# One ring of fourteen slots, with the scan in place, for a ring of six and a ring of eight, in a Mamba and mixing block on 8 cores

**Trace summary.** The page is one execution under the profiler, slowest core; times in us unless marked ns, Lnnn a source line. Parts: engine busy times, 40 slices in busy tenths (PEclk is TensorE's granted clock), DMA queues, the critical chain, the costliest instruction groups (busy, mean ns, idle before and its releaser), DMA issues. The chain is left out here.

```text
span 652.4 us, 6453 instructions; the slowest of 8 cores (644.0 to 652.4 us)
## 1 busy us (share of the span) xinstructions
PE 468.8 (72%) x1860; PEld 293.1 (45%) x1860; DVE 542.8 (83%) x1178; ACT 331.8 (51%) x539; POOL 380.2 (58%) x169
## 2 busy tenths in 40 slices
PE   0495799999699969879976667884689989440004
PEld 0273577775566646545533333443444444440003
DVE  5794866543979699689997799999999977799997
ACT  2411232225668968968888679894444521240002
POOL 0544514300989869749999399998777800088000
PEclk9999799999799989889999699997698888565557
DMA  8996411301523322123266144565044310000001
GB/s 238 329 341 191 150 65 65 98 0 56 173 65 129 105 76 80 64 69 125 76 231 251 39 177 178 190 212 227 22 141 145 113 65 0 1 2 1 1 1 65
DMA packets 25397, 74.26 MB, mean 114 GB/s; under 512 B 4034, under 2 KB 4418, under 8 KB 24274
## 3 DMA queue, kind: packets, MB, share of 16 engines
q1 hardware_dynamic: 25362, 73.85, 33.4%
HBM read 72.76 MB, written 1.08 MB: 113 GB/s over the span
## 5 line engine op out<-in xcount | busy, mean ns | idle before, releaser
L833 POOL TENSOR_TENSOR vy<-u_sb,bbc 128x1024 f32<-128x1024 f32 x128 | 303.5, 2400 | 92.1 <-DVE hring L984 51.9
L984 DVE TENSOR_TENSOR_SCAN hring<-bank_pair,vy 128x512 f32<-128x512 f32 x256 | 293.0, 1202 | 27.5 <-issue 19.2
L713 ACT ACTIVATE bank_pair<-dt_sb,alog 128x512 f32<-128x512 f32 x256 | 176.0, 690 | 85.8 <-DVE hring L984 84.7
L451 PE MATMUL bank<-idn,hring 128*128 128x128 f32 x512 | 76.4, 297 | 58.4 <-DVE hring L984 58.4
L364 PE MATMUL bank<-hT_part,w_parts 128*128 128x512 f32 x384 | 100.0, 415 | 13.2 <-DVE tmp L949 9.8
L451 PEld LDWEIGHTS bank<-idn,hring 128*128 128x128 f32 x512 | 61.3, 150 | 103.1 <-DVE hring L984 97.8
L465 PE MATMUL bank<-tmp,idn 128*128 128x512 f32 x192 | 97.9, 636 | 3.4 <-DVE zth L1003 3.4
L364 PEld LDWEIGHTS bank<-hT_part,w_parts 128*128 128x128 f32 x384 | 73.8, 194 | 36.2 <-issue 15.8
L806 POOL TENSOR_TENSOR w_parts<-wring,w_parts 128x1024 fp32r<-128x1024 f32 x16 | 38.2, 2392 | 63.3 <-DVE w_parts L908 43.7
L529 PE MATMUL bank<-wring,z_sb 128*128 128x512 f32 x128 | 68.9, 694 | 1.6 <-DVE z_sb L1023 1.6
L694 ACT ACTIVATE tmp<-bank,ccm 128x512 f32<-128x512 f32 x96 | 64.9, 676 | 0.0
(11 more groups left out here) (153 smaller groups left out, 518.9 us busy)
## 6 DMA issues: line engine op xcount, KB each, us to landing
wring<-in_w_in SPq DMA_DIRECT2D x32, 512.0 KB, 3.5
bbc<-b_rows SPq DMA_DIRECT2D x64, 256.0 KB, 4.3
wring<-in_w_mod SPq DMA_DIRECT2D x32, 512.0 KB, 5.2
dt_sb<-in_w_mod_cols SPq DMA_DIRECT2D x8, 1024.0 KB, 13.7
wring<-in_w_out SPq DMA_DIRECT2D x16, 512.0 KB, 4.2
vy<-in_x SPq DMA_DIRECT2D x4, 512.0 KB, 8.9
u_sb<-in_x SPq DMA_DIRECT2D x1, 1024.0 KB, 11.7
out_y<-dt_sb SPq DMA_DIRECT2D x2, 512.0 KB, 3.0
```

The source lines that it names most:

```text
L451: mm = pe.transpose(ps[4 + tt][:, j * P:(j + 1) * P], hring[:, (GK * step + j) % HR, M0 + tt * P:M0 + (tt + 1) * P], idn[:])
L713: act.activation(ps[6 + i % 2][:], dt_sb[:, kt, :], ACT.Exp, scale=alog[:, kt, n:n + 1]).then_inc(s["da_ready"], 1)
L833: pool.tensor_tensor(vy[:, i % VR:i % VR + 2], u_sb[:, kt % UR:kt % UR + 2], b, ALU.mult).then_inc(s["v_ready"], 1)
L984: dve.tensor_tensor_scan(hring[:, i % HR], ps[6 + i % 2][:], vslot(i), 0.0, ALU.mult, ALU.add).then_inc(s["scan_done"], 1)
```

**Timings so far.**

| what | us |
|---|---|
| median of 3 runs | 653.82 (652.9 to 669.3) |
| the profiled execution | 654.23 |
| its span, slowest of 8 cores | 652.4 (644.0 to 652.4) |
| VectorE busy | 542.8 (83%) |
| TensorE busy | 468.8 (72%) |
| GpSimd busy | 380.2 (58%) |
| ScalarE busy | 331.8 (51%) |
| scans, first and last start | 168.1 to 527.4 |
| granted TensorE clock, mean of the core | 0.867 |

**Computes.**

```python
proj = hidden_states @ in_proj_w
x, z = jnp.split(proj, 2, axis=-1)
xc = silu(causal_conv(x, conv_w) + conv_b)
dt = softplus(rmsnorm(ssm_p[..., :R]) @ dt_proj_w.T + dt_bias)
A = -jnp.exp(A_log)
def step(h, inp):
    x_t, dt_t, B_t, C_t = inp
    dA = jnp.exp(dt_t[..., None] * A)
    dBx = dt_t[..., None] * B_t[:, None, :] * x_t[..., None]
    h = dA * h + dBx
    y = jnp.einsum('bdn,bn->bd', h, C_t)
    return (h, y)
y = (ys + D_param[None, :, None] * xc) * silu(z)
out = jnp.einsum('bdl,hd->blh', y, out_proj_w)
# then: x + ga * out; layer norm; x + gb * ffn(h), where the ffn has 50 sinkhorn turns over 4 x 4
```

**Patch.** One tensor `ring` of 14 + 2 slots replaces `vy` (6 + 2) and `hring` (8); the memory is the same. GpSimd writes v into slot i % 14, the scan reads v there and writes h over it, and TensorE transposes h from it. The scan's wait for `h_turned` is gone; GpSimd waits for `h_turned` of the step that last used its two slots (before: for the scan that last read them). For slot i that is 14 products back; before, it was 6. Other uses of the memory (the input x, the squares, the scaled y, the gated products) get other places in it.

```diff
--- before.py
+++ after.py
@@ -37,7 +37,7 @@
 GK = 4
 NG = KD // GK
 STEPS = NG * N
-HR, VR, UR, BR, WR = 8, 6, 8, 4, 5
+HR, UR, BR, WR = 14, 8, 4, 5
 HEAD = 4
 EXTRA = 2
 OTHER_MOD = 8
@@ -139,8 +139,7 @@
             part("xc_place", [P, HEAD, T])
             pairs += [part(f"w_parts{HEAD + i}", [P, 2, H]) for i in range(EXTRA)]
         u_sb = sb("u_sb", [P, UR, T])
-        vy = sb("vy", [P, VR + MT, T])
-        hring = sb("hring", [P, HR, T])
+        ring = sb("ring", [P, HR + MT, T])
         bbc = sb("bbc", [P, BR, T])
         z_sb = sb("z_sb", [P, KD, TM])
         xc_sb = sb("xc_sb", [P, KD, T])
@@ -190,7 +189,7 @@
         s = {n: ctx.enter_context(nc.semaphore(n)) for n in names}
 
 
-        x4 = vy[:].rearrange("p (q a) t -> p q (a t)", q=TT)
+        x4 = ring[:, 0:TT * 2].rearrange("p (q a) t -> p q (a t)", q=TT)
         xn = xc_sb[:, KD // 2:KD].rearrange("p (q a) t -> p q (a t)", q=TT)
         modw = [dt_sb[:, 4 * r:4 * r + 4].rearrange("p (i a) t -> p i (a t)", i=2) for r in range(4)]
         c_bc, c_th, junk = (tmp[:, 2 * i:2 * i + 2].rearrange("p a t -> p (a t)") for i in range(3))
@@ -201,11 +200,11 @@
         xpw = z_sb[:, 0:KD * E // TM].rearrange("p a t -> p (a t)").rearrange("p (k e) -> p k e", e=E)
         ssq = tmp[0:E + 1, 4]
 
-        def vslot(i):
-            return vy[:, i % VR]
+        def slot(i):
+            return ring[:, i % HR]
 
         def ysum(tt):
-            return vy[:, VR + tt]
+            return ring[:, HR + tt]
 
         def weighed(step, tt):
             return tmp[:, MT * (step % WS) + tt]
@@ -232,10 +231,10 @@
         h2T = dt_sb[:, 8:12].rearrange("p a (b t) -> p (a b) t", t=TM)
         prod = dt_sb[:, 12:14]
         preT = dt_sb[:, 12].rearrange("p (q c) -> p q c", q=MT)
-        sq_out = hring[:, 0:2].rearrange("p a t -> p (a t)")
-        yp = hring[:, 2:6].rearrange("p (q a) t -> p q (a t)", q=MT)
-
-        gated = [t.rearrange("p (i a) t -> p i (a t)", i=S) for t in (vy[:, 0:8], xc_sb[:, 0:8])]
+        sq_out = ring[:, 8:10].rearrange("p a t -> p (a t)")
+        yp = ring[:, 10:14].rearrange("p (q a) t -> p q (a t)", q=MT)
+
+        gated = [t.rearrange("p (i a) t -> p i (a t)", i=S) for t in (ring[:, 0:8], xc_sb[:, 0:8])]
         diag = tmp[:].rearrange("p a (b c) -> p (a b) c", c=P)
         xres = u_sb[:, 0:4].rearrange("p (q a) t -> p q (a t)", q=MT)
         Tb = xc_sb[:, 8, 0:MT * S * S]
@@ -449,7 +448,7 @@
                         pe.wait_ge(s["sum_done"], MT * (step - 1 - ON_DVE * N) + tt + 1)
                     for j in range(GK):
                         mm = pe.transpose(ps[4 + tt][:, j * P:(j + 1) * P],
-                                          hring[:, (GK * step + j) % HR, M0 + tt * P:M0 + (tt + 1) * P], idn[:])
+                                          slot(GK * step + j)[:, M0 + tt * P:M0 + (tt + 1) * P], idn[:])
                     mm.then_inc(s["h_turned"], 1)
 
             def accumulate(step):
@@ -827,10 +826,10 @@
                     i, kt = GK * step + j, GK * g + j
                     if n == 0:
                         pool.wait_ge(s["u_done"], kt // 2 + 1)
-                    if i >= VR:
-                        pool.wait_ge(s["scan_done"], i - VR + 2)
+                    if i >= HR:
+                        pool.wait_ge(s["h_turned"], MT * ((i - HR + 1) // GK + 1))
                     b = bbc[:, step % BR].rearrange("p (o t) -> p o t", o=1).to_broadcast([P, 2, T])
-                    pool.tensor_tensor(vy[:, i % VR:i % VR + 2], u_sb[:, kt % UR:kt % UR + 2], b, ALU.mult).then_inc(s["v_ready"], 1)
+                    pool.tensor_tensor(ring[:, i % HR:i % HR + 2], u_sb[:, kt % UR:kt % UR + 2], b, ALU.mult).then_inc(s["v_ready"], 1)
 
             pool.wait_ge(s["gb_ready"], 1)
             pool.wait_ge(s["h2_done"], MT)
@@ -978,10 +977,7 @@
                 if i % 2 == 0:
                     dve.wait_ge(s["v_ready"], i // 2 + 1)
                 dve.wait_ge(s["da_ready"], i + 1)
-                if i >= HR:
-
-                    dve.wait_ge(s["h_turned"], MT * ((i - HR) // GK + 1))
-                dve.tensor_tensor_scan(hring[:, i % HR], ps[6 + i % 2][:], vslot(i), 0.0, ALU.mult, ALU.add).then_inc(s["scan_done"], 1)
+                dve.tensor_tensor_scan(slot(i), ps[6 + i % 2][:], slot(i), 0.0, ALU.mult, ALU.add).then_inc(s["scan_done"], 1)
 
             def add_state(step, tt):
```

**After the run.** The edit cost 0.66% of the run time.

The changed kernel is slower by 0.66%: the ratio to the kernel before is 1.0066, with a 95% interval of 1.0039 to 1.0093. It took 657.5 to 658.6 us, the kernel before 652.1 to 654.5 us; these times and every ratio leave out the executions in which the cores of a die were granted a lower clock, which is why the changed kernel's plain median is higher (665.9 us). The profiled execution took 657.45 us. GpSimd may now be fourteen slots ahead, which is seven of its instructions, since one instruction fills two slots; before, it was six slots, or three instructions.

What follows compares the result with a forecast made beforehand. VectorE was taken to bound the scan stage, GpSimd a close second. From 653.8 us, less at most 4.7 and perhaps half a microsecond, plus up to 2.7 for overlap, it gave 649 to 656, likeliest 651.5 us, range 647.0 to 656.0.

Steps and rivals of the forecast that it cites:

- the scan in place: Scans on VectorE: writing where it reads adds no instructions, sizes or bytes; a scan should stay at 1.2 us.
- VectorE bounds the stage: Scan stage, 162.3 to 527.4 us: VectorE sets the pace, 293.0 us busy with 256 scans; GpSimd's products take 303.5 us.
- GpSimd's wait of 51.9 us for a free slot: GpSimd's idle time until a scan frees one of six v slots; most of it was called slack that moves.
- TensorE's delays: GpSimd, tied to the transposes, gets products late by some 2 us in several of 64 steps: near 662 us, held unlikely.
- the term for the overlap: VectorE's making of u, 4.49 us for two, three times, overlapped by GpSimd: if a fifth longer, 2.7 us more.
- The other term, 4.7 us of waits on GpSimd: VectorE's idle time ahead of scans, three times, waiting for a GpSimd product: at most 4.7 us to be saved.

**Why the prediction was wrong.**

The prediction was 651.5 us, a small gain, with a range of 647.0 to 656.0 us; the kernel took 657.5 to 658.6 us, a ratio of 1.0066 to before.

**The main cause of the measured outcome.** GpSimd may run fourteen slots ahead instead of six, so it no longer stands still while VectorE makes u (the input of GpSimd's products, six instructions), resets dt (three) and gates (three). These twelve VectorE instructions keep all their tensor operands in SBUF, and one that is issued during a product of GpSimd waits until the product is over. They took 19.1 us on every core before, and 17.7 to 25.2 us after, the most on the core that became the slowest, whose scan stage grew by 7.8 us, 6.1 us of it in the twelve. With GpSimd's lead held to six slots again, and the single ring, the scan in place and the wait for the transposes kept, they took 19.4 us and the kernel ran at a ratio of 0.9989 (0.9970 to 1.0007). With the long lead kept but GpSimd held back around just these instructions they took 12.3 us and the ratio was 0.9902 (0.9864 to 0.9939).

The Trainium skill, "SBUF — State Buffer", section "Who interferes with whom", states this as a rule: VectorE and GpSimd share a pair of ports under an exclusive lock, taken by a VectorE instruction with two SBUF inputs (against a GpSimd instruction that reads SBUF) or by a tensor_scalar in a two-port mode, and whoever comes first keeps it for the whole instruction. The traces here agree as far as they reach: a reset of four elements takes 2.13 us while a product runs and 0.23 us otherwise; a product that is issued while an instruction that makes u runs takes 3.33 us and not 2.35; scans and skip terms, with one input in PSUM, take 1.20 us and 0.47 us in either kernel. The mode in which the reset ran is not shown by any trace. A waiting instruction does not always come next: the last gating on two cores took 5.23 us, alone 1.20 us, and stood through the rest of one product and the whole of the next.

**What was right.** VectorE bounds the stage, and GpSimd's wait of 51.9 us for a free slot was slack. The scan in place costs nothing (1204 ns against 1202). TensorE's delays, which the prediction named as the way to a slower kernel (products late by some 2 us in several steps, 662 us), did not reach the scans: VectorE waited 3.0 us for products on the slowest core, 2.35 us of it for one product that had waited for a row of B. That way was wrong although the side it pointed to came true.

**The step that failed: the term for the overlap.** The sum was 653.8 less at most 4.7 for waits on GpSimd and half a microsecond of small waits, plus up to 2.7 us for the making of u if it became a fifth longer while GpSimd runs. For that last term the slowest core measured 6.1 us. Three things were wrong in it.

- It named the wrong instructions. The making of u became shorter on every core (14.0 us for six before, 7.6 to 11.6 after). In the kernel before its second half already met a product: 4.49 us for two, when two without a product take 2.34 us. The 4.49 us were read as the cost of the instructions, where nearly half of them was a wait.
- It left out the resets and the gatings, without a reason. Three resets went from 0.7 to 4.5 or 6.4 us, three gatings from 4.4 to between 3.9 and 9.0 us. The wait is at least what is left of the other engine's 2.35 us instruction, whatever the length of one's own. A reset comes right behind the making of u, and the product that had waited for the making of u starts just ahead of it, so each reset that met a product took nearly a whole one, 2.12 to 2.13 us.
- It took a sum over one core where the metric is the slowest of eight. The wait for one of six slots tied GpSimd's products to the scans, so that all cores had the same overlaps (14.0, 0.7 and 4.4 us for making u, resets and gatings). Without it the products start when a row of B lands or a transpose ends, and each core draws its own overlaps: their mean rose by only 2.0 us (19.1 to 21.1), the worst by 6.1, and which core is the slowest changes from one execution to the next.

**The other term, 4.7 us of waits on GpSimd, gave nothing either.** VectorE idled 27.4 to 29.0 us ahead of its scans before and 26.6 to 30.7 after. A scan needs a decay from ScalarE as well, and that came hardly earlier than the product did: on core 3, the slowest before, the idle time of 27.5 us (4.7 for GpSimd, 3.4 for ScalarE, 19.2 without a name) became 27.9 us, 27.6 of it for ScalarE and none for GpSimd. The idle time rose by 1.3 and 1.9 us on cores 4 and 5, where it is part of the loss. That is settled only in part: on core 4, one wait for a row of B, by way of a product, grew from 1.60 to 2.35 us. On core 5 VectorE idled 30.6 us as well with the lead held to six slots, and that kernel was not slower, so the long lead is not needed for it.

**What moving the resets showed.** With the long lead, giving the three resets to ScalarE took 4.1 us off the mean stage of the six cores that can be compared (0.2 to 7.4 us each); in the kernel before the same edit took 1.6 us off the mean of eight. So the resets' price is the meeting and not the operation. Two cores of the changed kernel with this edit were granted a lower clock, so no time of the whole kernel can be compared, and the resets' share of the 0.66% is open.

**What to carry to other kernels.**

A longer ring is not free for an engine off the path: what it waited for also fixed when it ran, and here its standing still was what kept it out of the way of the bounding engine. Before lengthening the lead of GpSimd, list every VectorE instruction with all its tensor operands in SBUF, however small, and price each at what is left of an instruction of GpSimd, here up to 2.2 us, and 4.0 us where the next one was let in first. Where such instructions are few and known, let GpSimd wait for them explicitly: with the ring of fourteen slots and four filled slots as the cushion this took the kernel to 1% below the kernel before.

**What was not expected of the hardware.**

- A TENSOR_SCALAR of 128x4 took 0.23 us alone. In the changed kernel it took 2119 to 2131 ns in 18 of 24 cases, each time right behind an instruction that makes u and during a product of GpSimd (2.35 us).
- Two TENSOR_TENSOR of 128x1024 took 2.34 us with GpSimd at rest, and 4.49 us or 4.65 us with products running; the product that came second in turn took 3.33 us instead of 2.35 us. Either side can be the one that waits.
- Two TENSOR_TENSOR of 128x1024 that were issued during a product took 5.23 us instead of 1.20 us: they stood until the product that followed it was over too.
